# Attention block on TensorE: three pairs of banks scored in a row, then value products of one step and a half, in place of two pairs and one step

## Chip, cores and metric

The kernel runs on one core of a Trainium2 chip. The metric is the device time of one execution in microseconds (us), lower being better.

## What is computed

The input is one sequence of 2048 rows of 128 float32 numbers. It passes through an attention layer of 16 heads of 8 columns and then through a small feed-forward layer, both with a layer norm ahead and a residual.

```python
def kernel_func(q, k):
    scores = jnp.einsum('bhqd,bhkd->bhqk', q, k) / jnp.sqrt(HD)
    w = jax.nn.relu(scores)
    return w / (jnp.sum(w, axis=-1, keepdims=True) + KERN_EPS)
...
out = jnp.einsum('bhqk,bhkd->bhqd', kernel_func(q, k), v)
out = out.transpose(0, 2, 1, 3).reshape(Bx, Sx, D) @ w_out + b_out
y = x + out
attention = (y - mu) * jax.lax.rsqrt(var + LN_EPS) * gamma + beta
...
real = x @ jnp.cos(theta + theta_noise)
imag = x @ jnp.sin(phi + phi_noise)
ffn = jnp.sqrt(real * real + imag * imag)
```

The attention weights are a relu of the scores, divided by their sum, so no exponential is needed. Nearly all work is in three things: the scores (2048 x 2048 for each of 16 heads), their relu, and the product of the result with the values.

## The kernel before

**Tiling.** The queries are taken in four passes `c` of 512. In a pass the 16 heads come as four groups `g` of four heads, and for each group the 2048 keys come in 16 tiles `k` of 128. A pass thus has 64 steps, the whole kernel 256. In the text a step's number counts from 0 to 255 over all passes, and (2, 9) means tile 9 of group 2 in its pass.

**One step.** `score_step` (line 1103) issues four matmuls, one for each head of the group (line 1135). Each contracts over 32 rows only, and the four lie in the four row groups of the array. Each writes 128 keys x 512 queries, which is one bank of PSUM. Heads 0 and 1 are the early pair of banks, heads 2 and 3 the late pair. PSUM has three such pairs, `sc0` to `sc2` (`PSUM_PAIRS = 3`), used in turn: pair number n lies in `sc(n % 3)`. The two remaining banks, `pv0` and `pv1`, collect the value products.

**The relus.** ScalarE (ACT) and VectorE (DVE) move each pair from PSUM into `w_buf` in SBUF with a relu: ACT takes one bank (lines 603 and 611), DVE the other (lines 783 and 790). In 74 of the 256 steps, which the tables `FIRST_BOTH_LATE` and `BOTH_LATE` name, ACT takes both banks of the late pair with one instruction of 1024 columns, and DVE does other work in that time. `w_buf` holds four steps. Each relu counts up `relu_act` or `relu_dve`.

**The values.** `value_step` (line 1139) multiplies the four relu results by the values of that key tile (line 1171). Its four matmuls contract over 128 rows and give 9 columns each (8 of the head and the sum of the weights), in the four column groups of the array. In the trace each float32 matmul shows as two MATMUL rows, so a step has eight. The 16 steps of a group add up in one bank, which ACT copies out to `pv_sb` (`take_pv`, line 615).

**What sets the order.** Each engine has its own instruction stream in program order, tied to the others by semaphores. On TensorE `run_pass` (line 1238) issues the scores of step s, then a piece of other work if one is due there, then the values of step s - 2 (`LAG = 2`). The other work is a list by step: projections of keys, queries and values and transposes in the first steps, three later query projections, and in each later pass the output projection, a transpose and two halves of the feed-forward layer, 26 pieces in all. ACT and DVE have lists of their own (`after_pass` and `run_pass`, lines 663 and 910), placed after the relus of a step.

**The wait that ties scores to relus.** Before it scores pair n, TensorE waits until pair n - 3, which used the same banks, has been emptied:

```python
emptied = pair - PSUM_PAIRS + 1
if emptied > 0:
    pe.wait_ge(relu[0], emptied)
    if half == 0:
        pe.wait_ge(relu[1], emptied)
```

The value products of step s wait for `relu[0]` and `relu[1]` of that step in the same way. After the last step there is a tail of transposes, projections and norms.

Of the kernel before, what the change touches and what calls it, by code (L numbers as in the profile page):

```python
# [34 lines left out]
P = 128  # L35
S, D, H = 2048, 128, 16
HD = D // H
NT = S // P
TPC = 4
NC = NT // TPC  # L40
CW = TPC * P
G = 4
# [6 lines left out]
LAG = 2  # L49
# [31 lines left out]
def block_kernel(nc, x, w_qkv, w_out, b_out, gamma, beta, theta, phi, theta_noise, phi_noise, out):  # L81
# [3 lines left out]
    with ctx:  # L85
# [222 lines left out]
        def pair_bank(c, s, late):  # L308

            return (2 * (STEPS * c + s) + late) % PSUM_PAIRS  # L310

# [12 lines left out]
        with nc.Block() as block:  # L324
# [227 lines left out]
            def _(act):  # L552
# [467 lines left out]
            def _(pe):  # L1020
# [82 lines left out]
                def score_step(c, s):  # L1103

                    g, k = divmod(s, NT)
                    first = c == 0
                    if k == 0:
# [4 lines left out]
                    if first and g == 0 and k == 1:  # L1112
                        pe.wait_ge(rep_ready, 3)
                    if first and g == 0 and k % TPC == 0 and k > 0:
                        pe.wait_ge(k0_loaded[k // TPC], 64)
                    if first and g > 0 and k == 0:
                        pe.wait_ge(k_loaded[g], 64)
                    for half in range(2):
                        buf = pair_bank(c, s, half)
                        pair = 2 * (STEPS * c + s) + half  # L1120
                        emptied = pair - PSUM_PAIRS + 1
                        if emptied > 0:
                            pe.wait_ge(relu[0], emptied)
                            if half == 0:
                                pe.wait_ge(relu[1], emptied)
                        elif buf == 0:
                            pe.wait_ge(xT_ready, 2)
                        elif buf == 2:
                            pe.wait_ge(rep_ready, 3)
                            pe.wait_ge(v_ready, 1)  # L1130
                        for i in (2 * half, 2 * half + 1):
                            if i == 3 and emptied > 0:
                                pe.wait_ge(relu[1], emptied)
                            rows = slice(32 * i, 32 * i + 32)
                            last = nc.tensor.matmul(sc[buf][:, i % 2, :], k_rep[rows, g, k * P:(k + 1) * P],  # L1135
                                                    q_rep[rows, g, :], start=True, stop=True)
                        last.then_inc(scores[half], 1)

                def value_step(c, s):

                    g, k = divmod(s, NT)
                    first = c == 0
                    bank = pv[g % 2]
                    pe.wait_ge(relu[0], 2 * (STEPS * c + s) + 2)
                    if k == 0:
                        if first:
                            pe.wait_ge(v_pad, g + 1)
                        if not first or g >= 2:
                            pe.wait_ge(pv_out, G * c + g - 1)
                        if first and g == 1:  # L1150
                            pe.wait_ge(v_ready, NC)
                        if first and g >= 2:
                            pe.wait_ge(q_lo_ready, g)
                        if not first and g == 0:
                            pe.wait_ge(q_lo_ready, NC)
                        if not first and g == 1:
# [5 lines left out]
                    if first and g == 0 and k == 0:  # L1162
                        pe.wait_ge(k_hi_ready, k_turn(1))
                        pe.wait_ge(k_lo_ready, k_turn(1))
                    if first and g == 0 and k % TPC == 0:
                        pe.wait_ge(v_ready, k // TPC + 1)

                    for i in range(HPG):
                        if i == 1:
                            pe.wait_ge(relu[1], 2 * (STEPS * c + s) + 2)  # L1170
# [19 lines left out]
                def project_out(part):  # L1190
                    pe.wait_ge(oT_ready, part.n + 1)
                    if part.half is None:
                        pe.wait_ge(pv_out, G * (part.j + 1))
                    else:
# [43 lines left out]
                def run_pass(c, hooks):  # L1238

                    for s in range(STEPS):  # L1240
                        score_step(c, s)
                        if s < LAG and c > 0:
                            value_step(c - 1, STEPS - LAG + s)
                        if s == 0:
                            if c == 0:
                                project_k(1)
                            continue
                        g, k = divmod(s - 1, NT)
                        for at, hook in hooks:
                            if at == (g, k):  # L1250
                                hook()
# [7 lines left out]
                run_pass(0, [((0, 0), lambda: transpose_x(2)), ((0, 1), lambda: project_v(1)),  # L1259
# [4 lines left out]
                         + [(q_step(c), lambda c=c: project_q(c)) for c in range(1, NC)] + [((3, 11), ffn_means)])  # L1264
                pe.wait_ge(consts_loaded, 64)
                pe.wait_ge(ffn_w_ready, 1)
                for c in range(1, NC):
                    run_pass(c, after_pass(c - 1))
                for s in range(STEPS - LAG, STEPS):
                    value_step(NC - 1, s)  # L1270
# [60 lines left out]
```

## Time and profile before

| | us |
|---|---|
| median of 2 runs | 412.94 (412.8 to 413.07) |
| the profiled execution, its own time | 411.52 |
| its span, first to last instruction | 409.7 |
| TensorE busy | 401.5 (98%) |
| VectorE busy | 331.8 (81%) |
| ScalarE busy | 337.9 (82%) |
| granted TensorE clock | 0.998 of full speed |

The profile is of one execution. A busy TensorE is not one at its peak: matmuls overlap, and an instruction counts as busy from its issue to its modelled end. To see what a step costs, one reads the starts of its instructions, not their durations. The same holds on ACT and DVE, where one instruction begins a little before the one ahead of it has ended.

### The profile page before, as it was taken

The page shows a single profiled execution, that of the slowest core. Times are in us where ns is not written, and L with a number is a line of the kernel's source. Part 1 is how long each engine was busy: PE and PEld are TensorE (multiplying, and loading weights), DVE is VectorE, ACT ScalarE, POOL GpSimd, SP SyncE. Part 2 cuts the span into 40 slices and gives each one's busy share as a digit, 9 for nine tenths or more (in the row PEclk, how much of TensorE's full clock was granted, in tenths as well). Part 3 has the DMA queues.
Part 4 walks back from the last instruction along what each step waited for, and adds up shares of the span by engine and source line. Part 5 has one row for each costly group of instructions (what it writes and reads, how often), then busy time and mean ns, then how long its engine had stood idle before and what let it go on. Part 6 is the DMA issues. An engine that isn't in the chain of part 4 may idle for free.

```text
span 409.7 us, 9124 instructions
## 1 busy us (share of the span) xinstructions
PE 401.5 (98%) x3579; PEld 105.0 (26%) x3579; DVE 331.8 (81%) x654; ACT 337.9 (82%) x611; POOL 49.4 (12%) x57
## 2 busy tenths in 40 slices
PE   8999999999999999999999999999999999999995
PEld 6332222222222222222222222222222322222233
DVE  6877888888888888778878888777778888777856
ACT  4979888888888898788888798888888798889864
POOL 2004000069301010001301000000100001000111
PEclk9999999999999999999999999999999999999999
DMA  5118841010031101001021100001012000000200
GB/s 173 44 50 154 162 111 53 2 26 28 3 95 29 53 2 26 28 2 54 27 67 43 53 2 24 29 2 54 26 53 59 1 27 2 28 0 27 71 0 27
DMA packets 11742, 17.56 MB, mean 43 GB/s; under 512 B 3684, under 2 KB 5364, under 8 KB 11316
## 3 DMA queue, kind: packets, MB, share of 16 engines
q1 hardware_dynamic: 11556, 16.84, 15.3%
q8 instruction: 29, 0.48, 0.5%
q10 hardware_dynamic: 144, 0.13, 0.2%
q14 instruction: 13, 0.11, 0.1%
HBM read 3.99 MB, written 5.11 MB: 22 GB/s over the span
## 4 chain that ended last, share of the span: by engine, by line
PE 94%; DVE 2%; ACT 2%; issue 1%; POOL 0%; POOLq 0%; DVEq 0%
PE pv L1171 59%; PE sc L1135 27%; PE pv L1032 4%; PE pv L1086 1%; ACT k_hi L564 1%; DVE k_lo L744 1%; ACT w_buf L603 1%; ACT v_sb L577 0%; PE pv L1178 0%; ACT w_buf L611 0%; DVE x L978 0%; PE sc L1287 0%; PE pv L1037 0%; PE pv L1049 0%; PE sc L1032 0%
## 5 line engine op out<-in xcount | busy, mean ns | idle before, releaser
L1171 PE MATMUL pv<-w_buf,v_sb 128*9 128x512 f32 x2048 | 267.5, 595 | 0.0
L783 DVE TENSOR_SCALAR w_buf<-sc 128x512 f32<-128x512 f32 x256 | 177.0, 691 | 61.7 <-PE sc L1135 49.0
L603 ACT ACTIVATE w_buf<-sc 128x512 f32<-128x512 f32 x256 | 153.2, 599 | 55.8 <-PE sc L1135 55.6
L611 ACT ACTIVATE w_buf<-sc 128x512 f32<-128x512 f32 (+1 forms) x254 | 182.7, 719 | 0.0
L1135 PE MATMUL sc<-q_rep,k_rep 32*128 32x512 f32 x1024 | 131.5, 495 | 0.0
L790 DVE TENSOR_SCALAR w_buf<-sc 128x512 f32<-128x512 f32 x182 | 124.9, 687 | 0.0
L1135 PEld LDWEIGHTS sc<-q_rep,k_rep 32*128 32x128 f32 x1024 | 49.9, 181 | 219.2 <-ACT w_buf L603 181.6
L1171 PEld LDWEIGHTS pv<-w_buf,v_sb 128*9 128x9 f32 x2048 | 32.9, 89 | 63.8 <-ACT w_buf L611 36.7
L494 POOL TENSOR_TENSOR oT<-o_raw,o_scale 128x512 f32<-128x512 f32 (+1 forms) x4 | 5.1, 1279 | 83.9 <-issue 60.8
L500 POOL TENSOR_TENSOR x<-x,mv 128x512 f32<-128x512 f32 (+1 forms) x5 | 4.3, 870 | 72.5 <-DVE x L891 60.4
L510 POOL TENSOR_TENSOR mag<-sq 128x256 f32<-128x256 f32 x6 | 4.4, 732 | 68.1 <-ACT sq L650 68.1
L514 POOL TENSOR_TENSOR x<-x,mag 128x512 f32<-128x512 f32 x3 | 3.9, 1284 | 51.4 <-ACT mag L660 51.4
L453 POOL TENSOR_TENSOR xn<-x_sb,mv 128x512 f32<-128x512 f32 x4 | 4.2, 1043 | 45.0 <-issue 45.0
L1032 PE MATMUL pv<-xT,w 128*32 128x512 f32 x64 | 8.5, 603 | 0.8 <-DVE k_lo L744 0.4
L619 ACT COPY pv_sb<-pv 128x512 f32<-128x512 f32 x15 | 8.8, 586 | 0.0
L444 POOL MEMSET v_sb<- 128x1472 f32 x4 | 5.2, 1327 | 29.7 <-DVE inv_var L738 29.7
L1032 PE MATMUL pv<-ffn_w,x1T 128*32 128x256 f32 x96 | 6.4, 385 | 0.0
L660 ACT ACTIVATE mag<-mag,iv_p 128x128 f32<-128x128 f32 x16 | 5.4, 398 | 0.0
L484 POOL TENSOR_TENSOR x_sb<-x_sb,beta_b 128x512 f32<-128x512 f32 x4 | 5.1, 1292 | 0.0
L1086 PE MATMUL pv<-ident 128*128 128x128 f32 x12 | 2.9, 435 | 1.5 <-POOL ident L434 1.5
L744 DVE TENSOR_TENSOR q_lo<-pv,q_hi 128x512 fp32r<-128x512 f32 x4 | 2.8, 692 | 2.0 <-ACT q_hi L568 2.0
L456 POOL TENSOR_TENSOR xn<-xn,rstd 128x512 f32<-128x512 f32 x4 | 4.2, 1040 | 0.3
(130 smaller groups left out, 141.8 us busy)
## 6 DMA issues: line engine op xcount, KB each, us to landing
pv_dram<-pv_sb SPq DMA_DIRECT2D x15, 256.0 KB, 2.0
q_rep<-q_hi SPq DMA_DIRECT2D x30, 64.0 KB, 2.1
q_rep<-q_lo SPq DMA_DIRECT2D x30, 64.0 KB, 2.1
k_rep<-k_hi SPq DMA_DIRECT2D x6, 256.0 KB, 4.1
k_rep<-k_lo SPq DMA_DIRECT2D x6, 256.0 KB, 5.5
x_sb<-x_dram SPq DMA_DIRECT2D x3, 256.0 KB, 3.9
o_raw<-pv_dram SPq DMA_DIRECT2D x3, 256.0 KB
o_scale<-inverse_dram SPq DMA_DIRECT2D x3, 256.0 KB
```

The costliest lines, as they stand in the source:

```text
L444: nc.gpsimd.memset(v_sb[:, :, heads, HD + 1:VW], 0.0).then_inc(v_pad, 1)
L603: nc.scalar.activation(w_buf[:, s % W_STEPS, 0, :], early[:, 0, :], ACT.Relu).then_inc(relu[0], 2 if none else 1)
L611: nc.scalar.activation(w_buf[:, s % W_STEPS, 2:2 + n, :], late[:, 0:n, :], ACT.Relu).then_inc(relu[0], 1)
L619: nc.scalar.copy(pv_sb[:, :], bank[:, :]).then_inc(pv_out, 1)
L660: last = nc.scalar.activation(mag[:, t, :], mag[:, t, :], ACT.Sqrt, scale=iv_p[:, 1, t:t + 1])
L744: nc.vector.tensor_tensor(lo[:, cols], bank, hi[:, cols].bitcast(F32), ALU.subtract).then_inc(lo_ready, 1)
L783: nc.vector.tensor_scalar(w_buf[:, s % W_STEPS, 1, :], early[:, 1, :], 0.0, None, ALU.max).then_inc(relu[1], 2 if both else 1)
L790: nc.vector.tensor_scalar(w_buf[:, s % W_STEPS, 2 + n:4, :], late[:, n:2, :], 0.0, None, ALU.max).then_inc(relu[1], 1)
L1032: last = nc.tensor.matmul(out[j:j + VW], lhsT[:, j:j + VW], rhs, start=True, stop=True)
L1086: nc.tensor.matmul(bank[:, 0:P], ident[:, :], ident[:, :], start=True, stop=True)
L1135: last = nc.tensor.matmul(sc[buf][:, i % 2, :], k_rep[rows, g, k * P:(k + 1) * P], q_rep[rows, g, :], start=True, stop=True)
L1171: last = nc.tensor.matmul(bank[32 * i:32 * i + HD + 1, :], v_sb[:, k, HPG * g + i, 0:HD + 1], w_buf[:, s % W_STEPS, i, :], start=(k == 0), ...
```

## The change

TensorE's loop over steps becomes a loop over batches. Batch 0 scores pairs 0 and 1, and each of the 170 batches after it scores three pairs (3b - 1 to 3b + 1), so that all three pairs of banks are filled in a row. After that come the inserted pieces of the steps whose late pair was in the batch, and then the value products of three half steps. A half step is the 256 first or last queries of a step, so a step and a half is one step with matmuls of 512 columns and half a step with matmuls of 256. Where a group of heads begins, one batch makes two whole steps and the next one a single one. ACT's copy of a finished value bank (`take_pv`) comes after the step in whose batch the bank is finished, where it came after the second step of the next group; in ten of the fifteen places this is one step later. Two waits for constants that stood once between the passes now stand at the first places that need them. The relus, their split between ACT and DVE, the three pairs of banks and the waits on them stay.

```diff
-LAG = 2
+BATCHES = 1 + (2 * STEPS * NC - 2) // 3
...
+        def batch_pairs(b):
+
+            return range(0, 2) if b == 0 else range(3 * b - 1, 3 * b + 2)
+
+        def batch_values(b):
+
+            return 3 * b - 2 + ((3 * b - 3) % (2 * NT) == 0)
+
+        def take_step(m):
+
+            b = -(-(2 * NT * m + 2) // 3)
+            return batch_pairs(b)[-1] // 2
+
...
-                            if k == 1 and not c == g == 0:
-                                take_pv(G * c + g - 1, pv[(g + 1) % 2])
+                            m = G * c + g
+                            if m > 0 and NT * m + k == take_step(m):
+                                take_pv(m - 1, pv[(g + 1) % 2])
...
-                        last = nc.tensor.matmul(bank[32 * i:32 * i + HD + 1, :], v_sb[:, k, HPG * g + i, 0:HD + 1],
-                                                w_buf[:, s % W_STEPS, i, :], start=(k == 0), stop=(k == NT - 1))
-                    if k == NT - 1:
+                        last = nc.tensor.matmul(bank[32 * i:32 * i + HD + 1, lo:hi], v_sb[:, k, HPG * g + i, 0:HD + 1],
+                                                w_buf[:, s % W_STEPS, i, lo:hi], start=(k == 0 and lo == 0),
+                                                stop=(k == NT - 1 and hi == CW))
+                    if k == NT - 1 and hi == CW:
                         last.then_inc(pv_done, 1)
...
-                def run_pass(c, hooks):
-
-                    for s in range(STEPS):
-                        score_step(c, s)
-                        if s < LAG and c > 0:
-                            value_step(c - 1, STEPS - LAG + s)
...
-                        if s >= LAG:
-                            value_step(c, s - LAG)
...
+                def values(lo, hi):
+
+                    half = CW // 2
+                    while lo < hi:
+                        step, second = divmod(lo, 2)
+                        if second:
+                            value_step(step, half, CW)
+                        elif lo + 1 < hi:
+                            value_step(step, 0, CW)
+                            lo += 1
+                        else:
+                            value_step(step, 0, half)
+                        lo += 1
+
+                done = 0
+                for b in range(BATCHES):
+                    pairs = batch_pairs(b)
+                    for pair in pairs:
+                        score_pair(pair)
+                    for pair in pairs:
+                        if pair % 2:
+                            insert(pair // 2)
+                    if b == 0:
+                        continue
+                    values(done, max(0, batch_values(b)))
+                    done = max(0, batch_values(b))
+                values(done, 2 * STEPS * NC)
```

TensorE's stream in the steady part of the first pass, before (`sc` are the pairs of score banks, `pv` the value banks, x2 or x4 the matmuls in a row):

```order
L1135 MATMUL sc1<-q_rep,k_rep 128x512 x2
L1135 MATMUL sc2<-q_rep,k_rep 128x512 x2
L1171 MATMUL pv0<-w_buf,v_sb 9x512 x4
L1135 MATMUL sc0<-q_rep,k_rep 128x512 x2
L1135 MATMUL sc1<-q_rep,k_rep 128x512 x2
L1171 MATMUL pv0<-w_buf,v_sb 9x512 x4
L1135 MATMUL sc2<-q_rep,k_rep 128x512 x2
L1135 MATMUL sc0<-q_rep,k_rep 128x512 x2
L1171 MATMUL pv0<-w_buf,v_sb 9x512 x4
```

These are three steps. Two pairs are scored, one step of values follows, and the pair `sc1` of the second step comes one whole step after the `sc1` of the first. The same stretch of TensorE's stream now (line 1148 is the score matmul, line 1185 the value matmul):

```order
L1148 MATMUL sc2<-q_rep,k_rep 128x512 x2
L1148 MATMUL sc0<-q_rep,k_rep 128x512 x2
L1148 MATMUL sc1<-q_rep,k_rep 128x512 x2
L1185 MATMUL pv0<-w_buf,v_sb 9x256 x4
L1185 MATMUL pv0<-w_buf,v_sb 9x512 x4
L1148 MATMUL sc2<-q_rep,k_rep 128x512 x2
L1148 MATMUL sc0<-q_rep,k_rep 128x512 x2
L1148 MATMUL sc1<-q_rep,k_rep 128x512 x2
L1185 MATMUL pv0<-w_buf,v_sb 9x512 x4
L1185 MATMUL pv0<-w_buf,v_sb 9x256 x4
```

These two batches hold the work of three steps. Six score matmuls stand in a row where four stood, and each pair of banks is scored again exactly one batch later, behind the same two others.

On ACT only the copies of the value banks move. Around the first of them, at the beginning of the second group of heads, before:

```order
L603 ACTIVATE w_buf<-sc 128x512
L611 ACTIVATE w_buf<-sc 128x512
L619 COPY pv_sb<-pv 128x512
L603 ACTIVATE w_buf<-sc 128x512
L611 ACTIVATE w_buf<-sc 128x512
```

And now:

```order
L616 ACTIVATE w_buf<-sc 128x512
L624 ACTIVATE w_buf<-sc 128x512
L616 ACTIVATE w_buf<-sc 128x512
L624 ACTIVATE w_buf<-sc 128x512
L632 COPY pv_sb<-pv 128x512
```

The copy comes one step of relus later. DVE's and SyncE's streams are the same as before.

## Rows read from the trace of the kernel before

**Rows 1.** The page: busy time by engine, and the chain that ended last.

```profile
PE 401.5 (98%) x3579; PEld 105.0 (26%) x3579; DVE 331.8 (81%) x654; ACT 337.9 (82%) x611; POOL 49.4 (12%) x57
...
PE 94%; DVE 2%; ACT 2%; issue 1%; POOL 0%; POOLq 0%; DVEq 0%
PE pv L1171 59%; PE sc L1135 27%; PE pv L1032 4%; PE pv L1086 1%; ACT k_hi L564 1%; DVE k_lo L744 1%; ACT w_buf L603 1%; ACT v_sb L577 0%; PE pv L1178 0%; ACT w_buf L611 0%; DVE x L978 0%; PE sc L1287 0%; PE pv L1037 0%; PE pv L1049 0%; PE sc L1032 0%
```

**Rows 2.** Timeline of TensorE, 60 to 76 us: start, duration, instruction, count.

```profile
60.35 0.51 PE L1135 MATMUL sc<-q_rep,k_rep 32*128 32x512 f32 x4
60.79 1.05 PE L1171 MATMUL pv<-w_buf,v_sb 128*9 128x512 f32 x8
61.77 0.50 PE L1135 MATMUL sc<-q_rep,k_rep 32*128 32x512 f32 x4
...
75.90 0.50 PE L1135 MATMUL sc<-q_rep,k_rep 32*128 32x512 f32 x4
```

**Rows 3.** Timeline of all engines, one step from 202.5 us, and a step before it.

```profile
200.24 0.60 ACT L603 ACTIVATE w_buf<-sc 128x512 f32<-128x512 f32 x1 [0.33 <-PE sc L1135]
...
200.73 1.02 ACT L611 ACTIVATE w_buf<-sc 128x1024 f32<-128x1024 f32 x1
...
201.65 0.60 ACT L603 ACTIVATE w_buf<-sc 128x512 f32<-128x512 f32 x1
...
202.52 0.51 PE L1135 MATMUL sc<-q_rep,k_rep 32*128 32x512 f32 x4
...
203.06 0.60 ACT L603 ACTIVATE w_buf<-sc 128x512 f32<-128x512 f32 x1 [0.32 <-PE sc L1135]
203.06 0.69 DVE L783 TENSOR_SCALAR w_buf<-sc 128x512 f32<-128x512 f32 x1
203.55 0.59 ACT L611 ACTIVATE w_buf<-sc 128x512 f32<-128x512 f32 x1
203.67 0.68 DVE L790 TENSOR_SCALAR w_buf<-sc 128x512 f32<-128x512 f32 x1
203.93 0.19 PEld L1135 LDWEIGHTS sc<-q_rep,k_rep 32*128 32x128 f32 x4 [0.86 <-ACT w_buf L603]
```

**Rows 4.** The last three steps' value products, TensorE's matmuls and weight loads.

```profile
393.56 2.76 PE L1171 MATMUL pv<-w_buf,v_sb 128*9 128x512 f32 x24
...
393.99 0.11 PEld L1171 LDWEIGHTS pv<-w_buf,v_sb 128*9 128x9 f32 x4 [0.32 <-issue]
...
394.42 0.11 PEld L1171 LDWEIGHTS pv<-w_buf,v_sb 128*9 128x9 f32 x4 [0.32 <-issue]
```

**Rows 5.** Timeline around 77.3 us: a step whose second pair waited, and a query projection.

```profile
77.11 0.58 ACT L603 ACTIVATE w_buf<-sc 128x512 f32<-128x512 f32 x1
77.31 0.18 PEld L1135 LDWEIGHTS sc<-q_rep,k_rep 32*128 32x128 f32 x2 [0.86 <-issue]
...
77.74 0.18 PEld L1135 LDWEIGHTS sc<-q_rep,k_rep 32*128 32x128 f32 x2 [0.24 <-ACT w_buf L603]
...
78.17 1.06 PE L1032 MATMUL pv<-xT,w 128*32 128x512 f32 x8
...
78.62 0.11 PEld L1171 LDWEIGHTS pv<-w_buf,v_sb 128*9 128x9 f32 x4 [0.30 <-issue]
79.05 1.04 PE L1171 MATMUL pv<-w_buf,v_sb 128*9 128x512 f32 x8
...
79.30 0.58 ACT L568 CAST q_hi<-pv 128x512 fp32r<-128x512 f32 x1 [0.16 <-PE pv L1032]
79.92 0.69 DVE L744 TENSOR_TENSOR q_lo<-pv,q_hi 128x512 fp32r<-128x512 f32 x1 [0.68 <-ACT q_hi L568]
```

**Rows 6.** Timeline of TensorE: half of the feed-forward layer in 256 columns.

```profile
167.27 1.07 PE L1032 MATMUL pv<-ffn_w,x1T 128*32 128x256 f32 x16
168.16 1.04 PE L1171 MATMUL pv<-w_buf,v_sb 128*9 128x512 f32 x8
```

**Rows 7.** Score matmuls of line 1135: durations in ns, first and last start in us.

```profile
L1135 PE MATMUL sc<-q_rep,k_rep x1024: 477/497/502, 9.6 to 393.1; 32*128 32x512 f32 x171
```

**Rows 8.** Groups of ACT's instructions by form: count, busy us, mean ns.

```profile
L611 ACT ACTIVATE w_buf<-sc 128x1024 f32<-128x1024 f32 x74 | 75.4, 1019 | 0.0
```

More of the change, by code:

```diff
@@ L1101, in _, with score_pair @@
                 project_v(0)
-                def score_step(c, s):
+                def score_pair(pair):
+                    (c, s), half = divmod(pair // 2, STEPS), pair % 2
                     g, k = divmod(s, NT)
                     first = c == 0
-                    if k == 0:
+                    if k == 0 and half == 0:
                         if first and g == 0:
@@ L1111, in score_step @@
                             pe.wait_ge(q_loaded[g], 64 * (c + 1) - (64 if g == 0 else 0))
-                    if first and g == 0 and k == 1:
+                    if first and g == 0 and k == 1 and half == 0:
                         pe.wait_ge(rep_ready, 3)
-                    if first and g == 0 and k % TPC == 0 and k > 0:
+                    if first and g == 0 and k % TPC == 0 and k > 0 and half == 0:
                         pe.wait_ge(k0_loaded[k // TPC], 64)
-                    if first and g > 0 and k == 0:
+                    if first and g > 0 and k == 0 and half == 0:
@@ L1117, in score_step @@
                         pe.wait_ge(k_loaded[g], 64)
[L1118 to L1137, printed above, removed]
@@ L1139, in value_step @@
-                def value_step(c, s):
+                    buf = pair_bank(c, s, half)
+                    emptied = pair - PSUM_PAIRS + 1
+                    if emptied > 0:
+                        pe.wait_ge(relu[0], emptied)
+                        if half == 0:
+                            pe.wait_ge(relu[1], emptied)
+                    elif buf == 0:
+                        pe.wait_ge(xT_ready, 2)
+                    elif buf == 2:
+                        pe.wait_ge(rep_ready, 3)
+                        pe.wait_ge(v_ready, 1)
@@ new lines, in score_pair, with value_step @@
+                    for i in (2 * half, 2 * half + 1):
+                        if i == 3 and emptied > 0:
+                            pe.wait_ge(relu[1], emptied)
+                        rows = slice(32 * i, 32 * i + 32)
+                        last = nc.tensor.matmul(sc[buf][:, i % 2, :], k_rep[rows, g, k * P:(k + 1) * P],
+                                                q_rep[rows, g, :], start=True, stop=True)
+                    last.then_inc(scores[half], 1)
+                def value_step(step, lo, hi):
+                    c, s = divmod(step, STEPS)
@@ L1143, in value_step @@
                     bank = pv[g % 2]
-                    pe.wait_ge(relu[0], 2 * (STEPS * c + s) + 2)
-                    if k == 0:
+                    pe.wait_ge(relu[0], 2 * step + 2)
+                    if k == 0 and lo == 0:
+                        if not first or g >= 2:
+                            pe.wait_ge(pv_out, G * c + g - 1)
                         if first:
                             pe.wait_ge(v_pad, g + 1)
-                        if not first or g >= 2:
-                            pe.wait_ge(pv_out, G * c + g - 1)
                         if first and g == 1:
@@ L1161, in value_step @@
                             pe.wait_ge(sq_ready, 2 * c)
-                    if first and g == 0 and k == 0:
+                    if first and g == 0 and k == 0 and lo == 0:
                         pe.wait_ge(k_hi_ready, k_turn(1))
@@ L1236, in after_pass @@
                             ((2, 8), lambda: ffn(part, 1))]
[L1238 to L1253 removed]
                 def q_step(c):
                     return (c, 8 if c == 2 else 7)
[L1259 removed]
+                inserted = [[((0, 0), lambda: transpose_x(2)), ((0, 1), lambda: project_v(1)),
                              ((0, 2), lambda: project_k(2)), ((0, 3), lambda: transpose_x(3)),
@@ L1263, in _, with insert @@
                              ((0, 9), lambda: project_v(3))]
[L1264 to L1270, printed above, removed]
+                            + [(q_step(c), lambda c=c: project_q(c)) for c in range(1, NC)]
+                            + [((3, 11), ffn_means)]] + [after_pass(c - 1) for c in range(1, NC)]
+                def insert(step):
+                    c, s = divmod(step, STEPS)
+                    if step == 0:
+                        project_k(1)
+                    if s == 0:
+                        return
+                    for at, hook in inserted[c]:
+                        if at == divmod(s - 1, NT):
+                            hook()
+                def values(lo, hi):
[23 more added lines that the diff above has]
+                values(done, 2 * STEPS * NC)
                 halves = [Part(NC - 1, 0), Part(NC - 1, 1)]
```

5 lines of the change are left out of this document (4 added, 1 removed).

## The prediction

> **What bounds the kernel now.** I read the page first. TensorE is busy for 98% of the span and carries 94% of the chain that ended last, 59% of it in the value matmuls and 27% in the score matmuls; DVE and ACT carry 2% each [rows 1]. That names the engine, but not what a step costs, because matmuls overlap. So I went to the timeline of TensorE. There scores start at 60.35 us and at 75.90 us, eleven steps later [rows 2]: 1.414 us per step. Within one step it is 0.44 from the scores to the values (60.35 to 60.79) and 0.98 from the values to the next scores (60.79 to 61.77). The first scores start at 9.6 us and the last at 393.1 [rows 7], which is 383.5 us for 255 steps. Of these 255 x 1.414 = 360.6 are plain steps, and 22.9 are inserted pieces and the waits of the beginning.
>
> Do the relus hold TensorE up? The timeline of all engines answers. Scores start at 202.52. ACT and DVE both begin on the first pair at 203.06, 0.54 later. ACT begins its second bank 0.49 after its first (203.06, 203.55), and DVE 0.61 after (203.06, 203.67), and a relu takes 0.60 or 0.68 to its end [rows 3]. Where ACT takes both banks of a late pair, its next relu begins 0.92 later (200.73 to 201.65) and the instruction lasts 1.02 [rows 3]. So DVE needs 1.22 of the 1.41 us of a step and has room, but little. The two pairs of a step are empty at 0.54 + 0.69 = 1.23 and 0.54 + 0.61 + 0.68 = 1.83 us after its scores start. The second pair of the next step reuses the first of these and would start at 1.41: 0.18 to spare. The other is wanted only at 2.83. So TensorE is the bound now, and the relus just keep out of its way.
>
> **What the change removes and adds on TensorE.** Call the pairs of a batch A, B and C, and count time from the start of A.
>
> Value products. A pass over 512 columns takes 0.43: the weight loads of the last steps come at 393.99 and 394.42 [rows 4], and a step has two passes, 0.87. The remaining 0.98 - 0.87 = 0.11 is lost when TensorE turns from values to scores. Does cutting a step in halves cost anything? The feed-forward piece of 16 instructions of 256 columns takes 0.89 until the next work starts (167.27 to 168.16) [rows 6], and the projection of 8 instructions of 512 takes 0.88 (78.17 to 79.05) [rows 5]. Same columns, same time, so nothing. The values of a batch then take 1.5 x 0.87 + 0.11 = 1.41.
>
> Scores. A and B lie in different row groups and run together, as the four matmuls of a step do now, 0.43 for all. C uses the row groups of A again, so it comes behind it. How long behind is not in the trace, since no three pairs stand in a row there. Upper end: 0.43, if nothing overlaps, as for a pair that started alone at 77.74 and was followed at 78.17 [rows 5]. Lower end: half of that, 0.21, if C's weights load while A streams. The rows lean to the short end: from the start of the last pass of a float32 product of 512 columns (weights loaded at 78.62) to the engine that takes the result (79.30) it is 0.68 [rows 5], and from the start of scores to the relu only 0.54 [rows 3], so scores stream at least 0.14 faster than the 0.43 of such a pass. I take 0.21 behind A. Where C runs unhindered, a batch takes 0.21 + 0.43 + 1.41 = 2.05, or 1.37 per step where it was 1.414. This is what the change could gain: one turn between values and scores in three is gone.
>
> The Trainium skill says as much (TensorEngine Tiling (Array Packing), Key Properties): changing the tiling mode drains the engine. The 0.11 above agrees. By that rule alone the kernel would become faster, and this is the third rival below.
>
> **What it costs at the banks.** C's banks must be empty before C of the next batch is scored, and now all three pairs of a batch stand in one queue. DVE begins on A at 0.54, on B at 1.15 and on C at 1.76, and C is empty at 0.54 + 0.61 + 0.61 + 0.68 = 2.44. Where ACT takes both banks of a late pair, ACT is last. It ends at 0.54 + 0.49 + 0.49 + 1.02 = 2.54, if that pair is C, and at the same if it is A or B (0.54 + 0.92 + 0.49 + 0.59). TensorE follows a relu by 0.05: one ended at 77.11 + 0.58 = 77.69, and the pair that waited for it started at 77.74 [rows 5]. So the next C starts at 2.49, or 2.59, and not at 2.05 + 0.21 = 2.26. It is late by 0.23 to 0.33 if batches came every 2.05, and the values stand behind it in TensorE's stream. A cannot come earlier to make up for it, since it stands behind those values.
>
> The period T follows. C to values 0.43 [rows 5], values 1.41, then the next A. So A of batch n+1 comes 1.84 after C of batch n, and C of batch n+1 comes 2.49 (or 2.59) after A of batch n. Over two batches that is 4.33 (4.43), T = 2.165 (2.215). ACT takes both banks in 74 steps of 256 [rows 8]; with 1.5 steps in a batch that is 0.43 of the batches. Mean T = 2.165 + 0.43 x 0.05 = 2.19, or 1.46 per step. C then starts 2.19 - 1.84 = 0.35 after A, so anything C costs behind A up to 0.35 is hidden in this wait.
>
> **The sum.**
> - Batches: 170 from the first scores to the last. 170 x 2.19 = 372.3, against 360.6: +11.7.
> - After the last scores three and a half steps of values are left, where it was three: +0.4.
> - The 26 inserted pieces on TensorE (0.88 for the projection [rows 5]) now partly fill the wait: after one of them the relus have caught up and a batch runs in 2.05 instead of 2.19 once, at most 26 x 0.14 = 3.6. Not all come isolated: -2.
> - Some pieces now lie badly. A query projection is followed by a copy on ACT and a subtraction on DVE, which stand after the relus of their step. Where that step's late pair is A of a batch (steps 5, 41 and 56), the projection comes only after C's scores. The copy starts 1.13 after the projection (78.17 to 79.30) and DVE 0.62 after the copy [rows 5]: at 0.65 + 1.13 + 0.62 = 2.40. Only then follow B and C on DVE, and C is empty near 4.3, where the next C would start at 2.05 + 0.88 + 0.21 = 3.14. That is 1.2 each, less the wait that is counted already: 3 x 1.0. With about 1.2 for the other projections and the squares that share this place: +4.
> - ACT's copies of the value banks fall behind the relus of C, where ACT is idle until the next A: 0. DVE's list of norm pieces stands at the steps in which ACT takes both banks, so it fills a gap that is there: 0. If that cover were gone, each piece would cost up to its own length.
>
> Together 11.7 + 0.4 - 2 + 4 = +14.1 on the profiled execution of 411.5, which is 425.6. The median lies 1.4 above that execution, so 427.
>
> **Rivals.**
> 1. *C does not overlap with A at all.* Then C starts 0.43 after A, T = 0.43 + 0.43 + 1.41 = 2.27, and the relus (next C at 2.49 against 2.70) no longer bind. 170 x 2.27 = 385.9, +25.3, and +0.4, and some +2 for the badly placed pieces: 439 + 1.4 = 441. For it: no row shows two scores in a row on one row group. Against it: the 0.14 above.
> 2. *About no change.* T would have to be 2.12 (360.6 / 170). The inserted pieces would have to soak up the wait more than once each, or C be emptied 0.1 sooner, say because DVE has a free late pair whenever ACT takes both. Then 170 x 2.13 + small terms gives 415. Against it: with both banks on ACT, ACT itself ends at 2.54.
> 3. *The turn saved is all that counts, and the kernel becomes faster.* Then T = 2.05, 170 x 2.05 = 348.5, -12.1 + 0.4 + 1, or 401 + 1.4 = 402. It decides if C is empty by 2.05 + 0.21 - 0.05 = 2.21 after A's start. For it speaks the page, where DVE and ACT look idle for 18% [rows 1]. Against it: DVE has three relus in a row, which end at 2.44.
> 4. *The collisions weigh more.* The lists of ACT and DVE are laid out for two pairs per round; if half of their pieces hit C's relu, 5 to 8 us come on top: 433.
>
> **Chances and range.** Forecast 0.50, rival 1 0.14, rival 4 0.14, rival 2 0.12, rival 3 0.10. The range runs from 412 to 442: it leaves out rival 3 and takes in rival 1. A measurement of this kernel can tell about 2% from no change, 8 us here. Slower by over 2% (above 421.2): 0.78, within 2%: 0.14, faster by over 2% (below 404.7): 0.08.
>
> **What would show it.** In the new profile batches should come every 2.15 to 2.22 us in quiet stretches, with C's matmuls split off from A and B by a wait of TensorE for DVE's relu (line 797 or 804 there) or ACT's double one, 0.3 to 0.4 after A. TensorE should turn up in the list of waits as waiting for relus, and ACT and DVE should idle before each A for 0.3 us and more. Were the period 2.05 with C 0.21 behind A, the relus are faster than I read them and I am wrong in sign. Were it 2.27 with no wait, my reading of the score matmuls is wrong. Values with 256 columns should take half of 0.87.

## The result, and the profile after

The changed kernel takes 436.60 us (median of 2 runs, 436.04 to 437.15), against 412.94. The ratio is 1.059, with a 95% interval of 1.0575 to 1.061: slower by 5.9%. I had forecast 427 with a range of 412 to 442. The direction and the main mechanism came out as written, the size too small: +14 forecast, +24 measured.

The page of the changed kernel, to be read beside [rows 1]. Its profiled execution took 436.04 us.

```profile
span 434.2 us, 10394 instructions
...
PE 418.8 (96%) x4211; PEld 146.9 (34%) x4211; DVE 325.3 (75%) x654; ACT 337.6 (78%) x611; POOL 49.4 (11%) x57
...
PE 87%; ACT 7%; DVE 4%; issue 2%; POOL 0%; DVEq 0%; POOLq 0%
```

ACT and DVE are busy for as long as before, in a longer span. On the chain that ended last, ACT and DVE together went from 4% to 11%. TensorE still shows 96% busy, since a matmul counts until its modelled end (0.50 us for a score matmul), and that covers most of the waits. Whoever reads that share alone sees no wait at all.

The timeline of TensorE over four batches, to be read beside [rows 2]; columns are start, duration, instruction and count:

```profile
201.20 0.82 PE L1148 MATMUL sc<-q_rep,k_rep 32*128 32x512 f32 x6
201.95 1.48 PE L1185 MATMUL pv<-w_buf,v_sb 128*9 128x512 f32 x16
203.36 0.94 PE L1148 MATMUL sc<-q_rep,k_rep 32*128 32x512 f32 x6
204.22 1.48 PE L1185 MATMUL pv<-w_buf,v_sb 128*9 128x256 f32 x16
205.63 0.81 PE L1148 MATMUL sc<-q_rep,k_rep 32*128 32x512 f32 x6
206.37 1.48 PE L1185 MATMUL pv<-w_buf,v_sb 128*9 128x512 f32 x16
207.77 0.83 PE L1148 MATMUL sc<-q_rep,k_rep 32*128 32x512 f32 x6
208.53 1.48 PE L1185 MATMUL pv<-w_buf,v_sb 128*9 128x256 f32 x16
209.94 0.92 PE L1148 MATMUL sc<-q_rep,k_rep 32*128 32x512 f32 x6
```

In these rows the values always take 1.41 (201.95 to 203.36), as computed. The scores take 0.75, 0.86, 0.74 and 0.76. Two batches with no wait at all would have 0.66 each, as a run below shows. What is above that is the wait for C's banks. Three steps that took 3 x 1.414 = 4.24 take 4.43 here (201.20 to 205.63), exactly the sum of two batches that the prediction gives where ACT takes both banks once.

All engines in the second of these batches, to be read beside [rows 3]:

```profile
203.14 0.60 ACT L616 ACTIVATE w_buf<-sc 128x512 f32<-128x512 f32 x1
203.35 0.19 PEld L1148 LDWEIGHTS sc<-q_rep,k_rep 32*128 32x128 f32 x4 [0.43 <-ACT w_buf L624]
203.36 0.94 PE L1148 MATMUL sc<-q_rep,k_rep 32*128 32x512 f32 x6
203.79 0.18 PEld L1148 LDWEIGHTS sc<-q_rep,k_rep 32*128 32x128 f32 x2 [0.24 <-ACT w_buf L616]
203.90 0.60 ACT L624 ACTIVATE w_buf<-sc 128x512 f32<-128x512 f32 x1 [0.16 <-PE sc L1148]
203.90 0.69 DVE L804 TENSOR_SCALAR w_buf<-sc 128x512 f32<-128x512 f32 x1 [0.80 <-PE sc L1148]
```

A and B start together at 203.36. C's weights are loaded only at 203.79. What held them is the relu of the C before, which ACT began at 203.14 and ended at 203.14 + 0.60 = 203.74; TensorE followed 0.05 later. DVE meanwhile had idled for 0.80 for want of scores. That is the change in one picture: the engines that empty banks starve before A, and then hold up C.

**Where the 24 us are.** I counted all 171 batches by the distance of their first score matmuls. From the first start to the last they take 407.9 us, against 383.5 before.

| | after | before or forecast |
|---|---|---|
| 117 quiet batches, mean | 2.187 | forecast 2.19 |
| 170 batches at 2.187, against 255 steps | 371.8 | 360.6 |
| first 8 batches above that rate | 11.5 | 8.9 for the same pieces |
| 16 later batches with an inserted piece, above that rate | 12.9 | 14.0 |
| 5 places with uneven batches (two steps, then one) | 5.0 | not priced |
| 14 other batches of 2.4 or more | 6.7 | |
| sum | 407.9 | 383.5 |

Of the 14.0 before, 13.6 stand at the 16 steps with a piece and 0.4 at other steps. The first row is as predicted, to the last digit, though not all of what it is made of is. The period makes 11.2 us of the 24.4, and the rest is in the lower rows.

**What the mean of 2.187 is made of.** I took all sums of two neighbouring quiet batches in which the second C waits, 48 of them. With a double relu of ACT in the first batch the sum is 4.42 to 4.44 in 23 of 24, and 4.43 was computed. Without one, and with a late pair as the second C, it is 4.31 or 4.32 in 8 of 10, and 4.33 was computed. Without one, and with an early pair as the second C, it is 4.40 to 4.42 in all 14, and there the prediction had 4.33 too. Section 5 shows what is different in these.

### The profile page after: what moved, and what is told of

The parts are those of the page before. It is cut to its first block, busy times and chain, and to the rows that moved or that the text cites. A ratio compares the mean times of both kernels' runs of the same rounds, so it can differ in the third digit from the quotient of the medians.

```text
span 434.2 us, 10394 instructions
## 1 busy us (share of the span) xinstructions
PE 418.8 (96%) x4211; PEld 146.9 (34%) x4211; DVE 325.3 (75%) x654; ACT 337.6 (78%) x611; POOL 49.4 (11%) x57
## 4 chain that ended last, share of the span: by engine, by line
PE 87%; ACT 7%; DVE 4%; issue 2%; POOL 0%; DVEq 0%; POOLq 0%
PE pv L1185 50%; PE sc L1148 29%; PE pv L1046 5%; ACT w_buf L624 2%; ACT w_buf L616 2%; ACT v_sb L590 1%; DVE w_buf L797 1%; DVE w_buf L804 1%; PE pv L1100 1%; ACT pv_sb L632 1%; ACT q_hi L581 0%; PE pv L1193 0%; DVE q_lo L758 0%; DVE k_lo L758 0%; ACT v_sb L586 0%
## 5 line engine op out<-in xcount | busy, mean ns | idle before, releaser
L1185 PE MATMUL pv<-w_buf,v_sb 128*9 128x512 f32 (+1 forms) x2680 | 252.1, 493 | 0.3 <-DVE k_lo L758 0.3
L1148 PE MATMUL sc<-q_rep,k_rep 32*128 32x512 f32 x1024 | 152.9, 479 | 5.3 <-ACT w_buf L624 2.5
L1148 PEld LDWEIGHTS sc<-q_rep,k_rep 32*128 32x128 f32 x1024 | 66.4, 181 | 144.9 <-ACT w_buf L616 69.8
L1185 PEld LDWEIGHTS pv<-w_buf,v_sb 128*9 128x9 f32 x2680 | 58.8, 90 | 117.5 <-issue 76.7
L758 DVE TENSOR_TENSOR k_lo<-pv,k_hi 128x512 fp32r<-128x512 f32 x4 | 2.8, 692 | 4.4 <-ACT k_hi L577 4.3
L663 ACT ACTIVATE sq<-pv 128x512 f32<-128x512 f32 x6 | 3.6, 604 | 2.1 <-PE pv L1046 2.1
```

The source lines that it names most:

```text
L758: nc.vector.tensor_tensor(lo[:, cols], bank, hi[:, cols].bitcast(F32), ALU.subtract).then_inc(lo_ready, 1)
L1185: last = nc.tensor.matmul(bank[32 * i:32 * i + HD + 1, lo:hi], v_sb[:, k, HPG * g + i, 0:HD + 1], w_buf[:, s % W_STEPS, i, lo:hi], start=( ...
```

## The experiments

In all of these the ratio is to the kernel before, run on the same chip; the changed kernel itself stands at 1.0593.

### 1. Does the relus' queue set the period?

Two runs shorten the relus of the changed kernel and leave TensorE's work alone. The third does the same to the kernel before, as a control.

```diff
-                    nc.scalar.activation(w_buf[:, s % W_STEPS, 0, :], early[:, 0, :],
+                    nc.scalar.activation(w_buf[:, s % W_STEPS, 0, 0:480], early[:, 0, 0:480],
...
-                        nc.vector.tensor_scalar(w_buf[:, s % W_STEPS, 2 + n:4, :], late[:, n:2, :],
+                        nc.vector.tensor_scalar(w_buf[:, s % W_STEPS, 2 + n:4, 0:480], late[:, n:2, 0:480],
```

The other two relus are cut in the same way, and the columns left out are set to zero once at the beginning. So these kernels leave out 1/16 or half of the attention.

> The changed kernel with every relu 480 columns wide in place of 512; the last 32 columns of the weights are left at zero, which leaves 1/16 of the attention out. TensorE's work is the same. Theory A (the period is half of the time until C's banks are empty plus 1.84): a relu is shorter by 0.033 on DVE, C empty 0.10 sooner, the period 0.05 shorter in most batches: -6 to -9 us, 428 to 431. Theory B (the period is TensorE's own: scoring a third pair, turning, half steps): no change, 436.

Measured: 429.26 us, ratio 1.041. That is 7.6 us less by the ratios, for 1/16 of the relus' width. The quiet batches (the same 117) fell from 2.187 to 2.145. The sums of two of them, as above, fell by 0.10, as theory A says: from 4.31 to 4.21, and from 4.41 and 4.43 to 4.31 and 4.32.

> The same with relus 256 columns wide; half of the attention is left out. TensorE's work is the same. Theory A: nothing waits for a relu any more, and nearly all batches run in TensorE's own 2.07: 170 x (2.19 - 2.07) = 20 us less, and some 8 to 12 of the collisions and uneven batches: 404 to 409, below the kernel before. Theory B: 430 or more.

Measured: 409.08 us, ratio 0.992 (0.9906 to 0.9939), so 28 us less. Behind the first eight and away from pieces and uneven places, 127 of 131 batches now run in TensorE's own time. Timeline of TensorE in this run:

```profile
190.03 0.73 PE L1150 MATMUL sc<-q_rep,k_rep 32*128 32x512 f32 x6
190.69 1.48 PE L1188 MATMUL pv<-w_buf,v_sb 128*9 128x512 f32 x16
192.09 0.73 PE L1150 MATMUL sc<-q_rep,k_rep 32*128 32x512 f32 x6
192.76 1.48 PE L1188 MATMUL pv<-w_buf,v_sb 128*9 128x256 f32 x16
194.17 0.73 PE L1150 MATMUL sc<-q_rep,k_rep 32*128 32x512 f32 x6
```

The period is 2.07 (192.09 to 194.17), with 0.66 from the scores to the values. Per step that is 1.38, below the 1.414 of before. So the turn that the change saves is real, and it is there to be had only where the relus do not bind.

> The kernel before with relus 256 columns wide (half of the attention is left out), the control for the same edit on the changed kernel. Theory A (before the change TensorE sets the pace and the relus keep out of its way): steady steps stay at 1.41, only the few waits of the first steps and the pairs held by a table load go: 409 to 412. Were the relus a bound before as well, it would fall by 10 us or more, and the fall of 27 us that the changed kernel shows would prove little.

Measured: 411.34 us, ratio 0.9985 (0.9976 to 0.9994). Half of the relu work is worth 28 us in the changed kernel and 0.6 us in the kernel before. From the first scores to the last it is 28.8 us (407.9 to 379.1) and 1.5 us (383.5 to 382.0). The difference is at the beginning: in both edited runs the scores start only at 11.0 us, against 9.1 and 9.6. Whether clearing `w_buf` does that was not tried. Theory A stands either way. In the kernel before, the relus were as good as free.

### 2. Does cutting the values in halves cost anything?

```diff
+                    for lo in (0, CW // 2):
+                        hi = lo + CW // 2
...
-                        last = nc.tensor.matmul(bank[32 * i:32 * i + HD + 1, :], v_sb[:, k, HPG * g + i, 0:HD + 1],
-                                                w_buf[:, s % W_STEPS, i, :], start=(k == 0), stop=(k == NT - 1))
+                            last = nc.tensor.matmul(bank[32 * i:32 * i + HD + 1, lo:hi], v_sb[:, k, HPG * g + i, 0:HD + 1],
+                                                    w_buf[:, s % W_STEPS, i, lo:hi], start=(k == 0 and lo == 0),
+                                                    stop=(k == NT - 1 and lo > 0))
```

> The kernel before with each step's value products cut into two halves of 256 columns, twice as many cuts per step as the change makes. If cutting is free, as I predicted, 413 within 1 us. If each extra matmul costs its issue (some 10 ns for 4 column groups in parallel, 4 more rounds per step), up to 5 us more.

Measured: 413.39 us, ratio 1.0034 (1.002 to 1.0048), +1.4 us. The scores of this run go from 9.7 to 394.5 us, 384.8 against 383.5 in [rows 7], so 5 ns per step for four more matmuls (eight rows more in the trace). The change cuts one step in three, not the half that I assumed: its value products have 2680 rows in the trace against 2048, 632 more, which is 79 steps of 256. So its own share is about 0.4 us (an estimate, 1.4 x 79 / 256).

### 3. The places with uneven batches

```diff
-            return 3 * b - 2 + ((3 * b - 3) % (2 * NT) == 0)
+            return 3 * b - 2
```

> The changed kernel, with every batch making exactly a step and a half of values, also where a group of heads begins (there it made two steps and then one). Theory A (the relus' queue sets the period, and a batch with only one step of values comes too soon for them): in the changed kernel's trace each of the five places takes 7.3 to 7.7 us for three batches, 37.8 in all where 15 batches at 2.19 take 32.8, so this should give back 4 to 5 us: about 432. Theory B (the handing over of the value bank costs this, not the uneven batches): 0 to 1 us, about 436.

Measured: 435.87 us, ratio 1.0572 (1.0543 to 1.0602). The total says Theory B, and both are half wrong. The batches show why: each of the five places fell by 0.4 us (7.54 to 7.13 at the one below), 2.1 together, but the first eight batches grew from 29.0 to 31.1, because the very first batch of values became half a step and another piece had to wait longer. And at each place half of the excess stayed. Timeline of the changed kernel at such a place, TensorE and ACT:

```profile
248.71 0.73 PE L1148 MATMUL sc<-q_rep,k_rep 32*128 32x512 f32 x6
249.25 0.60 ACT L624 ACTIVATE w_buf<-sc 128x512 f32<-128x512 f32 x1 [1.04 <-PE sc L1148]
249.37 1.05 PE L1185 MATMUL pv<-w_buf,v_sb 128*9 128x512 f32 x8
249.75 0.58 ACT L632 COPY pv_sb<-pv 128x512 f32<-128x512 f32 x1
...
250.21 0.61 ACT L616 ACTIVATE w_buf<-sc 128x512 f32<-128x512 f32 x1
250.35 1.03 PE L1148 MATMUL sc<-q_rep,k_rep 32*128 32x512 f32 x4
...
250.70 1.04 ACT L624 ACTIVATE w_buf<-sc 128x1024 f32<-128x1024 f32 x1
...
251.79 0.50 PE L1148 MATMUL sc<-q_rep,k_rep 32*128 32x512 f32 x2 [0.42 <-ACT w_buf L624]
```

Three things meet. The batch from 248.71 has one step of values and is over after 1.64 us (250.35). ACT copies the value bank between A and B of it (249.75). Then it takes both banks of C (250.70, ended at 251.74), and the next C starts 251.79 - 250.35 = 1.44 after its A. I had written that the copy falls behind the relus of C and costs nothing. That holds in ten places. In these five the batch ends in an early pair, and "after the relus of that step" is after pair A of the next batch. The next run moves the copy alone:

```diff
-            return batch_pairs(b)[-1] // 2
+            return batch_pairs(b)[-1] // 2 + b % 2
```

> The changed kernel, in which ACT's copy of a finished value bank comes one step later where the batch that finishes the bank ends in an early pair (the five places with uneven batches); there it stood between pair A and pair B of the next batch. Theory A (the copy's 0.5 us stands before the relus of B and C, and ACT takes both banks of C there): the third batch of each place falls from 3.29 to about 2.8, -2 us in all: 434.5. Rival (the short batch before it is what counts): no change.

Measured: 435.18 us, ratio 1.0551 (1.0531 to 1.057), 1.7 us less. In this run's timeline C waits less at the same place:

```profile
249.29 0.73 PE L1148 MATMUL sc<-q_rep,k_rep 32*128 32x512 f32 x6
249.95 1.05 PE L1185 MATMUL pv<-w_buf,v_sb 128*9 128x512 f32 x8
250.93 0.74 PE L1148 MATMUL sc<-q_rep,k_rep 32*128 32x512 f32 x4
251.89 0.50 PE L1148 MATMUL sc<-q_rep,k_rep 32*128 32x512 f32 x2 [0.22 <-ACT w_buf L624]
...
253.72 0.73 PE L1148 MATMUL sc<-q_rep,k_rep 32*128 32x512 f32 x6
```

C starts 0.96 after A (250.93 to 251.89), and the batch takes 2.79 (250.93 to 253.72) where it took 3.29. The five places fell from 37.8 to 35.7 us: theory A, at its size. So the 5.0 us of these places are in part the short batch and in part the copy, and run e11 below, which mends both, takes 4.4 of them back.

### 4. Pieces that stand before B and C, and the first batches

> The changed kernel, in which ACT's copy and DVE's subtraction of query projections 2 and 3 come one step later, after the step whose late pair is C of the same batch, where they stood after its pair A. Prediction's term: 1.2 us for each such piece. In the changed kernel's trace the batch behind projection 2 takes 2.75 and the one behind projection 3 takes 3.34, where a quiet one takes about 2.2. Theory A (their place before B and C costs this): 0.5 + 1.1 less, 435.0. Rival (the pieces cost their time wherever they stand): no change, 436.6.

```diff
-((2, 9), lambda: take_q(2)), ((3, 8), lambda: take_q(3))
+((2, 10), lambda: take_q(2)), ((3, 9), lambda: take_q(3))
```

Measured: 435.18 us, ratio 1.0565 (1.0543 to 1.0586), 1.2 us less by the ratios and 1.1 in the batches (407.9 to 406.8). It is between the theories, nearer to theory A, and the batches tell why. TensorE's timeline in the changed kernel at projection 3:

```profile
108.01 0.73 PE L1148 MATMUL sc<-q_rep,k_rep 32*128 32x512 f32 x6
108.67 1.06 PE L1046 MATMUL pv<-xT,w 128*32 128x512 f32 x8
...
110.96 0.51 PE L1148 MATMUL sc<-q_rep,k_rep 32*128 32x512 f32 x3
111.77 0.50 PE L1148 MATMUL sc<-q_rep,k_rep 32*128 32x512 f32 x1 [0.30 <-DVE w_buf L797]
112.46 0.50 PE L1148 MATMUL sc<-q_rep,k_rep 32*128 32x512 f32 x2 [0.19 <-DVE w_buf L804]
...
114.30 0.73 PE L1148 MATMUL sc<-q_rep,k_rep 32*128 32x512 f32 x6
```

C starts 1.50 after A and the batch takes 3.34. With ACT's copy and DVE's subtraction a step later (the projection itself stays where it was):

```profile
110.83 0.73 PE L1148 MATMUL sc<-q_rep,k_rep 32*128 32x512 f32 x6
111.49 1.48 PE L1185 MATMUL pv<-w_buf,v_sb 128*9 128x512 f32 x16
112.90 0.91 PE L1148 MATMUL sc<-q_rep,k_rep 32*128 32x512 f32 x6
```

The batch takes 2.07, which is 1.3 less. The batch behind it takes 0.2 of that back (3.03 where it took 2.85), so the 1.2 that I had put on such a piece is about right there. At projection 2 the batch fell likewise, from 2.75 to 2.07, but the one behind it grew from 2.14 to 2.87. The step to which I moved the subtraction has another piece of DVE's in its list, which is the likely reason; no run separates the two. Moving such a piece helps only into a free gap.

> The changed kernel, where the second of two inserted pieces in batches 2 and 4 (value projection 1 and key projection 2 after each other; key projections 3 and 0) is issued after the values of the batch and not right behind the first. In the changed kernel's trace TensorE waits 1.5 us in each of these two batches for ACT or DVE to finish with the first piece. Theory A (pieces that feed one another stand too close in a batch): most of the two waits is filled with values: -2 to -3 us, 433.5 to 434.5. Theory B (the beginning is bound by ACT and DVE anyway): 0.

```diff
+                    due = [pair // 2 for pair in pairs if pair % 2]
+                    late = due.pop() if b in (2, 4) else None
...
+                    if late is not None:
+                        insert(late)
```

Measured: 436.30 us, ratio 1.0583, and 0.54 us less in the first eight batches (29.03 to 28.49). The total is not clear of the changed kernel's. The two waits of 1.5 us shrank to 0.64 and 0.23, but two of 0.85 us for DVE's k_lo appeared at the pieces behind them. So nearer to theory B: the first batches seem bound by a chain through ACT and DVE, which this order of TensorE's stream does not shorten. No other order was tried.

### 5. Could the order be saved?

ACT's double relus make C's banks late by 0.1. Without them DVE's own pieces need another place, and the idle time between C and the next A looked like one.

```diff
-            return s % NT in (BOTH_LATE if c else FIRST_BOTH_LATE)[s // NT]
+            return False
...
+                n = STEPS * c + NT * at[0] + at[1]
+                to = n + -n % 3
```

> The changed kernel, in which ACT never takes both banks of a late pair, and the other work of ACT and DVE outside the first group is moved by up to two steps, to the steps whose late pair is the last of a batch, where both engines idle until the next batch. Theory A: quiet batches are bound by DVE's three relus, C empty 2.44 after the start, mean period 2.155 where 2.19 was, with no batch sums of 4.43 left: -5; the collisions outside the first batches (6.6 us over 14 batches in the changed kernel) shrink by half: -3. About 428. Rival: the uncovered pieces on DVE, 5 us per pass, hit the next batch's relus and the kernel gets slower, 440.

Measured: 438.45 us, ratio 1.0641 (1.0623 to 1.0658), slower than the changed kernel. The rival had the direction right, at about half of its size. TensorE's timeline in a quiet stretch has

```profile
192.66 0.80 PE L1161 MATMUL sc<-q_rep,k_rep 32*128 32x512 f32 x6
...
194.81 0.93 PE L1161 MATMUL sc<-q_rep,k_rep 32*128 32x512 f32 x6
...
197.08 0.74 PE L1161 MATMUL sc<-q_rep,k_rep 32*128 32x512 f32 x6
...
199.15 0.99 PE L1161 MATMUL sc<-q_rep,k_rep 32*128 32x512 f32 x6
```

These three batches take 6.49, near the 3 x 2.155 that was expected. But the mean of all quiet batches is 2.188, no better than with the double relus. In 27 sums of two batches that have an early pair as the second C, the sum is 4.40 to 4.43 with no double relu at all. One of them:

```profile
289.63 0.74 PE L1161 MATMUL sc<-q_rep,k_rep 32*128 32x512 f32 x6
...
291.38 0.68 DVE L816 TENSOR_SCALAR w_buf<-sc 128x512 f32<-128x512 f32 x1
...
291.71 0.19 PEld L1161 LDWEIGHTS sc<-q_rep,k_rep 32*128 32x128 f32 x4 [0.86 <-ACT w_buf L627]
...
292.17 0.21 PEld L1161 LDWEIGHTS sc<-q_rep,k_rep 32*128 32x128 f32 x2 [0.27 <-issue]
...
294.05 0.73 PE L1161 MATMUL sc<-q_rep,k_rep 32*128 32x512 f32 x6
```

DVE's third relu ends 2.43 after A (291.38 + 0.68 = 292.06), as computed. But C's weights are loaded 0.11 after it, at 292.17, and C's matmuls start 0.03 later still. Where the second C is a late pair, here in the changed kernel, the follow-up is faster:

```profile
187.98 0.73 PE L1148 MATMUL sc<-q_rep,k_rep 32*128 32x512 f32 x6
...
189.73 0.68 DVE L797 TENSOR_SCALAR w_buf<-sc 128x512 f32<-128x512 f32 x1
...
190.46 0.18 PEld L1148 LDWEIGHTS sc<-q_rep,k_rep 32*128 32x128 f32 x1
...
192.29 0.85 PE L1148 MATMUL sc<-q_rep,k_rep 32*128 32x512 f32 x6
```

The relu ends at 190.41, and the weights of C's second matmul, which waits for it, are loaded 0.05 later; the sum is 4.31. The code differs in this: a late pair starts its first matmul as soon as ACT's bank is empty and waits for DVE only before its second, while an early pair waits for both engines before its first. In the trace a wait instruction of its own, 0.05 long, then stands between DVE's relu and the weight load. No run takes it away, so that it costs the 0.1 is argued and not shown. Whatever the cause, the sums above say that a double relu adds 0.10 to 0.12 where the second C is a late pair, and only 0.02 where it is an early one. So e7 had little to win.

Its loss of 2 us is elsewhere. The 16 batches with an inserted piece of TensorE stand 18.0 us above the rate of 2.187 where they stood 12.9, while the uneven places and the other late batches gave 3.2 back. In batches with a piece of DVE before B and C, C is late again (2.6, 2.75 and more). DVE idles only 0.20 and 0.45 before the A's of two quiet batches, and its pieces take 0.5 to 0.8.

> The last two edits together, and even batches except the first one (with all batches even, each of the later places gained 0.4 us, but the first batches lost 2). If the parts add: 428 - 2.5 - 2 = about 424. It stays slower than the kernel before, since the period of 2.155 per step and a half (1.437 per step) is above 1.414.

Measured: 433.79 us, ratio 1.0536. It misses its 424 by 10 us, about what e7 had missed.

> Four edits together on the changed kernel: queries later, copy later, even batches except the first one, the second inserted piece of batches 2 and 4 behind the values. The relus and their split stay. If all add: 1.6 + 2 + 2 + 0.4 = 6 us less, about 430.5. What then is left above the kernel before should be the period: 170 x 2.19 against 255 x 1.414, 12 us, and some 5 us of other collisions and of the first batches.

Here the diffs of the sections above are taken together, with the even batches as

```diff
-            return 3 * b - 2 + ((3 * b - 3) % (2 * NT) == 0)
+            return 3 * b - 2 + (b == 1)
```

Measured: 431.44 us, ratio 1.0461 (1.0442 to 1.0479), 5.4 us less than the changed kernel where 6 were expected. Each of the five places now takes 6.6 to 6.8 us for three batches, where the plain rate gives 6.56. The parts nearly add up, and 4.6% remain. No run here that computes the whole result beats the kernel before; none is recommended.

## Why the prediction was right, and where it was off

- **The bound moves to the relus at C's banks: right.** Periods of 2.07 and 2.36 alternate, with C 0.34 and 0.52 after A, and the mean of 117 quiet batches is 2.187 where the sum gave 2.19. Runs e2, e3 and e5 show the cause and not only the place. That the mean fits to the last digit is in part luck: the sum had two kinds of batches and there are three. The third, an early pair as C after DVE's three relus, comes to 4.41 for two batches where I had 4.33, because "TensorE follows a relu by 0.05" was read from one pair of one kind; for this kind it is 0.11 to the weight load and 0.14 to the matmul.
- **Cutting in halves is free: nearly.** 1.4 us when all 256 steps are cut, so by estimate 0.4 us for the change's 79. The order's rows show the one cut in three steps.
- **C 0.21 behind A when unhindered: wrong, without effect.** It is 0.34, with C's weights loaded 0.11 after A and its matmuls 0.23 after that (run e3, 192.09, 192.20 and 192.43), but the values then follow C after 0.32 and not 0.43. The sum is 0.66 for 0.64, and the free period 2.07 for 2.05. Rival 1, no overlap, is excluded by the same rows.
- **"At most 26 x 0.14, say -2" for pieces that fill the wait: a little too much.** The 16 later batches with a piece stand 12.9 above the rate where 14.0 stood before, with 0.4 of waits at other steps in it: -1.1, or -0.7 for the pieces alone.
- **"+4" for badly placed pieces: undersized.** 6.7 us stand in 14 batches behind the first ones and 2.6 more in the first eight. The single piece was priced right at projection 3 (1.2, measured 1.3, of which 0.2 came back behind it) and too high at projection 2 (0.7, and nothing was won there by moving it); the third that I named, step 5, has a key projection and lies in the first batches. But I counted projections and squares alone. By the trace a table load on ACT (2.87 at 81.24), two double relus close together (2.79 at 255.70 and at 260.56), ACT's pieces of the feed-forward layer (2.56 at 294.02) and a piece of DVE's list ahead of the norm (2.94 at 144.29) also stand before C. I had put DVE's list at 0. No run takes these away one by one.
- **"ACT's copies fall behind the relus of C: 0": the step that failed.** It is wrong in five places of fifteen, exactly where batches are uneven. And the sum took all 170 batches as a step and a half. With the short batch these places cost 5.0 us that stood nowhere in the sum. The description of the change has both, a batch of two steps with one of a single step behind it, and the copy moved; I had read them as a detail of the code.
- Rival 3 would have needed C's banks empty by 2.21 (my forecast) or 2.36 (2.07 + 0.34 - 0.05, as measured). Run e3 is that case, and there the time is 409, not the 402 that I gave. Its period is 2.07 and not 2.05, which is about 3.7 us over 170 batches; the first eight batches take 27.3, 1.8 more above their rate than the kernel before; and the five places cost 1.5. How much of this could be mended with the relus out of the way was not tried.

In short: period +11.2, uneven places +5.0, other late batches +6.7, first batches +2.6, pieces -1.1, together +24.4. I had +11.7, 0, +4 for the next two together, -2, and +0.4 for the values left at the end. That last term came out near 0.3: from the last score matmul to the end it is 16.9 us, and it was 16.6. That the total lies inside the range owes something to its width of 30 us.

## What to carry to other kernels

Grouping like work to save turns on one engine also groups what the next engine must take over. With n banks in turn and n filled in one burst, the last of them must be emptied within one burst and one pause, and the emptying engines starve before the first. Write the loop as "bank free after start" plus "next start after bank", add both and halve; here it gave the single sums to 2%, and the mean closer than that by luck. Read "next start after bank" separately for each kind of wait in the code. Then look at every place where the pattern is irregular, and at every piece in the emptying engines' lists: after a change of the pattern, "after this step" is another moment.

## What I had not expected of the hardware

- Three pairs of score matmuls in a row, with the third on the row groups of the first, take 0.66 us to the first value matmul where two pairs take 0.44. So a second round on a row group costs 0.22 us, half of a pass over 512 columns in the value products (0.43), though both have 512 columns. The score operands are float32r (`k_rep`, `q_rep`) and show one MATMUL row for each matmul; those of the value products are float32 and show two.
- Relus 1/16 narrower took 7.6 us off the changed kernel while TensorE showed 96% busy before it. The busy share of TensorE hides such waits: a score matmul counts for 0.50 us, and where C started 0.43 after A (203.36 to 203.79) no idle time shows between them.
- A matmul whose own weight load waits for a relu follows it by 0.05 us, after ACT's (203.74 to 203.79) and after DVE's (190.41 to 190.46). Where a wait instruction of its own stands in front, it is 0.11 to the weight load (292.06 to 292.17). That the wait instruction is the cause was not tested.
